# Recurrence: every projection of a group issued twice on TensorE into the same place

## The diff under test

In the helper that issues the projections of a unit, each matmul is issued a second time with the same weights, input and place in PSUM. Both start a new sum, so the second writes the same values again. The semaphore is raised by the last one, as before.

```diff
                 def project(weights, bank_n, x, due):
                     for m in due:
-                        ins = pe.matmul(slot(bank(bank_n), m), weights[:, P * m:P * m + P], x, start=True, stop=True)
+                        for _ in range(2):
+                            ins = pe.matmul(slot(bank(bank_n), m), weights[:, P * m:P * m + P], x, start=True, stop=True)
                     return ins
```

## What the kernel has to compute

```python
q, k, v = heads(h @ Wq), heads(h @ Wk), heads(h @ Wv)
drive = heads(h @ Wspike)
alpha_base = heads(silu(h @ Wau + bau) @ Wad + bad)
def step(carry, ins):
    s, mem = carry
    mem = DECAY * mem + dt
    spike = (mem > THR)                      # in value
    mem = mem - spike * THR
    alpha = sigmoid(at + asp * spike)        # 1 where no spike is active
    beta = sigmoid(bt + sum(spike * bsp))    # 0 where no spike is active
    s = s * alpha[..., None]
    pred = einsum('bhk,bhkv->bhv', kt, s)
    s = s + (beta * kt)[..., None] * (vt - pred)[:, :, None, :]
    return (s, mem), einsum('bhk,bhkv->bhv', qt, s)
```

## Baseline

| | |
|---|---|
| time, median of 3 runs | 1744.34 us (1743.28 to 1744.69) |
| profiled execution, own time | 1741.61 us |
| its span, slowest core | 1739.8 us (cores 1730.7 to 1739.8) |
| TensorE busy | 1324.4 us, 76% |
| VectorE busy | 1272.0 us, 73% |
| ScalarE busy | 884.0 us, 51% |
| GpSimd busy | 690.0 us, 40% |
| granted TensorE clock, mean of the cores | 0.780 to 0.791 |

### Profiler output for the unedited kernel

How to read it: one execution, slowest core, us unless ns; L and a number is a source line. 1 busy time by engine, 2 the same in 40 slices (tenths; PEclk the granted TensorE clock), 3 DMA queues, 4 the chain that set the end, 5 groups by cost and what they waited for, 6 DMA issues and landing times. The chain is left out here.

```text
span 1739.8 us, 54082 instructions; the slowest of 8 cores (1730.7 to 1739.8 us)
## 1 busy us (share of the span) xinstructions
PE 1324.4 (76%) x22822; PEld 962.1 (55%) x22822; DVE 1272.0 (73%) x3086; ACT 884.0 (51%) x1822; POOL 690.0 (40%) x678
## 2 busy tenths in 40 slices
PE   4235788888888888888875468888878888888885
PEld 2124666666666666666643246665646566565564
DVE  5487787777777876663212489999889999999982
ACT  4334444444444554555212236666656666666663
POOL 0324555555555655554310033344343333333320
PEclk8555766666666876877555669999999999989997
DMA  2100000000000000000001200003021020020000
GB/s 48 54 1 2 3 3 3 3 3 3 3 2 3 3 4 3 3 4 3 4 2 64 91 10 26 26 26 102 25 86 29 26 89 26 26 89 26 25 26 19
DMA packets 23362, 43.16 MB, mean 25 GB/s; under 512 B 4849, under 2 KB 15537, under 8 KB 22354
## 3 DMA queue, kind: packets, MB, share of 16 engines
q1 hardware_dynamic: 23122, 39.71, 7.5%
HBM read 22.27 MB, written 0.26 MB: 13 GB/s over the span
## 5 line engine op out<-in xcount | busy, mean ns | idle before, releaser
L1700 PE MATMUL ps<-layer_wqkv,xs 128*128 128x512 f32 x392 | 194.4, 620 | 20.2 <-POOL xs L1659 10.6
L1290 DVE TENSOR_TENSOR_SCAN ps<-small_consts,ps 128x64 f32<-128x64 f32 x512 | 149.6, 292 | 21.9 <-DVE rc_resets L1238 0.5
L1311 DVE TENSOR_TENSOR rc_state<-rc_state_decayed,ps 128x256 f32<-128x256 f32 x128 | 53.3, 416 | 140.2 <-PE ps L759 89.1
L553 POOL TENSOR_TENSOR rc_state_decayed<-rc_state,rc_p 128x256 f32<-128x256 f32 x128 | 82.8, 647 | 160.4 <-DVE rc_state L1311 159.2
L1750 PE MATMUL ps<-kt,qt 128*64 128x64 f32 x2048 | 87.2, 249 | 55.4 <-ACT kt L1872 55.4
L1271 DVE TENSOR_TENSOR ps<-rc_thresholds,ps 128x60 f32<-128x60 f32 x512 | 112.3, 219 | 12.1 <-DVE ps L1290 0.5
L1684 POOL TENSOR_TENSOR pr<-pr,rs 128x1024 f32<-128x1024 f32 x32 | 60.9, 1902 | 150.7 <-DVE rs L2026 150.7
L1750 PEld LDWEIGHTS ps<-kt,qt 128*64 128x64 f32 x2048 | 78.9, 161 | 71.5 <-issue 71.5
L1657 POOL COPY xs<-xa 64x160 f32<-64x160 f32 x33 | 10.2, 309 | 261.5 <-PE ps L1700 195.2
L1700 PEld LDWEIGHTS ps<-layer_wqkv,xs 128*128 128x128 f32 x392 | 70.0, 196 | 77.2 <-issue 63.1
L742 PE MATMUL ps<-rc_ux,rc_kd_rows 32*64 32x128 f32 x1024 | 76.3, 377 | 45.0 <-ACT rc_ur L1033 26.2
(11 more groups left out here) (320 smaller groups left out, 3791.8 us busy)
## 6 DMA issues: line engine op xcount, KB each, us to landing
vs<-vs SPq DMA_DIRECT2D x33, 384.0 KB, 3.5
layer_wqkv<-in_wqkv SPq DMA_DIRECT2D x6, 1536.0 KB, 8.1
vs<-vs SPq DMA_DIRECT2D x32, 128.0 KB, 3.6
layer_wo_pairs<-in_wo SPq DMA_DIRECT2D x6, 512.0 KB, 8.0
layer_w<-in_w SPq DMA_DIRECT2D x6, 341.0 KB, 6.8
layer_w<-in_w SPq DMA_DIRECT2D x6, 192.0 KB, 6.0
x_stream<-in_x SPq DMA_DIRECT2D x4, 256.0 KB, 7.7
gate_wff<-in_L_attn_Wff SPq DMA_DIRECT2D x3, 256.0 KB, 3.5
```

What stands on the lines that cost most here:

```text
L553: return pool.tensor_tensor(out, x, y, ALU.mult)
L1290: dve.tensor_tensor_scan(links[:, to:to + SCAN], s.ratios, links[:, link(k):link(k) + SCAN], 0.0, ALU.mult, ALU.add).then_inc(q["resets"], 1)
L1700: ins = pe.matmul(ps[:, bank0 + m, :], xs[:, j % 2, HALO:HALO + TILE], wqkv[:, l % 2, col + 512 * m:col + 512 * m + 512], start=True, stop ...
```

## Timing with the edit

Run time went up by 1.3%.

The kernel with every projection issued twice is slower by 1.3%: the ratio to the kernel before is 1.0128, 95% interval 1.0108 to 1.0148, which is 22 us of 1744.5. Its three undisturbed executions took 1765.3, 1765.6 and 1769.4 us; three more, of 1809 to 1817 us, in which the cores of one die ran at a lower granted clock than the others, are not compared.

A forecast was written before the change was run, and what follows sets the result against it. About 15 recurrence groups were taken as bound by TensorE and VectorE, neither with much room. Added work of 3.6 us against a clock gain of 3 to 4 leaned to 0.4 us lost a group, 6 in all: 1750 us, range 1718 to 1800.

The forecast's parts named there:

- The side: Whole kernel: slower, by 6 us in all; chances 0.54 slower by over 0.2%, 0.12 within 0.2%, 0.34 faster.
- two terms near 3.6 us each: Per recurrence group: 3 to 4 us gained from the clock through VectorE, against 3.6 us for 16 added projections.
- the forecast's own case of a clock that does not rise: All recurrence groups: without a clock rise, 15 x 5 us are added, giving 1815 us.
- a clock that comes back early and lets VectorE collect 3 to 4 us a group: Behind the query projections: full clock near 524 instead of 538 us, 7 us off matmul time, VectorE passing 3 to 4.
- The price of a copy: Each group's 16 added projections: 0.3 us each at full clock, 0.55 at half, 60% on the path; 3.6 us mixed.
- the way to the other side: All groups: clock above 0.85, each gaining 1.5 us net, ending at 1722 us; faster by over 0.2% had chance 0.34.

## Looking back

### Why the range held and the reasoning half missed

**The main cause.** The change made the kernel 1.3% slower because the second issues of the k and v projections stand in TensorE's queue between the matmuls of the state chain (the work that carries the recurrence's state forward, eight steps a group), in a stretch where TensorE has no idle time and mostly runs at half the clock. With k and v issued once and every other projection twice the ratio to before was 0.9994 (0.9985 to 1.0004); with only k and v twice it was 1.0211 (1.0185 to 1.0237); with all twice 1.0128. In a steady group, a period of 128 tokens without output and without q, the two steps with k and v went from 12.25 to 14.24 us, and the whole group from 44.65 to 47.60; with k and v put back they took 11.85 us and the group 45.07. Whether the place in the queue alone would have been enough, without the half clock, was not tried in steady groups.

**Direction, size and range.** The forecast was a small loss of 6 us, 1750 us in a range of 1718 to 1800. The measured loss is 22 us, about 1766 us. The side and the range held; the size was off by nearly a factor of four. Luck had a part in both. The side was a lean (0.54 slower against 0.34 faster) on a balance of two terms near 3.6 us each, of which one hardly came, and the range reached 26 us to one side and 56 to the other. It did not even hold the forecast's own case of a clock that does not rise, 1815 us as written and 1819 by its sum of 15 x 5 us on 1744.

**The step that failed: a clock that comes back early and lets VectorE collect 3 to 4 us a group.** The prediction took one group, in which the clock came back to full at 538 us, 22 us after its drive projection, and held that twice the projections would bring it back near 524, 8 us after, and turn 18 us of matmul time at half the clock, k and v among it, into 11. Its own evidence for the worth of a higher clock was smaller, 1.8 us between a group of 46.04 us at 0.68 and one of 44.25 us at 0.85. In the group of the kernel after that answers to the one it took, which starts at 535.4 us, the clock did come back early, but did not stay (windows view in steps of 2 us: busy time of TensorE, its weight loads, VectorE, ScalarE and GpSimd, then the granted clock third from the end):

```profile
540.00:542.00 2.00, 2.00 (x62) 1.59 (x62) 0.64 (x2) 1.57 (x8) 2.00 (x3) 0.72 0.00 0
542.00:544.00 2.00, 2.00 (x24) 1.75 (x22) 1.93 (x9) 0.43 (x3) 0.22 (x1) 1.00 0.00 0
544.00:546.00 2.00, 0.77 (x69) 0.63 (x64) 1.90 (x10) 1.16 (x3) 0.00 (x0) 1.00 0.04 8
546.00:548.00 2.00, 1.81 (x92) 1.60 (x93) 1.83 (x11) 0.00 (x0) 0.65 (x1) 0.98 0.00 0
548.00:550.00 2.00, 1.80 (x18) 1.18 (x17) 1.90 (x11) 1.19 (x3) 0.00 (x0) 0.50 0.01 4
...
554.00:556.00 2.00, 2.00 (x33) 1.66 (x30) 1.39 (x5) 0.86 (x3) 2.00 (x3) 0.50 0.00 0
...
558.00:560.00 2.00, 2.00 (x24) 1.32 (x22) 0.89 (x4) 0.63 (x2) 0.49 (x1) 0.96 0.00 0
```

At full speed TensorE issued the q projections and then waited for the other engines (0.77 us busy in two), then came a run of small-block matmuls, and the clock fell at 548 us, half a microsecond after the first k matmul (547.44 us). It stayed at half through the rest of k and nearly all of v, up to about 558 us, 23 us after the drive projection, as late as before. The early rise paid for the copies of q: sixteen records took 2.05 us where eight had taken 2.08. The rest of it was spent where TensorE had to wait anyway. In steady groups, which have no q, the picture is much the same, and k stands wholly at half the clock, v for the most part. This is one that starts at 440.4 us, with k from 452.66 and v from 460.06 us:

```profile
446.37:448.37 2.00, 0.72 (x48) 0.55 (x51) 1.97 (x7) 0.23 (x2) 0.76 (x1) 1.00 0.00 0
...
452.37:454.37 2.00, 2.00 (x36) 1.96 (x28) 1.90 (x11) 1.02 (x2) 0.00 (x0) 0.50 0.03 8
454.37:456.37 2.00, 2.00 (x43) 1.71 (x43) 1.53 (x8) 0.42 (x3) 1.43 (x2) 0.50 0.00 0
456.37:458.37 2.00, 2.00 (x20) 1.77 (x20) 1.93 (x5) 0.16 (x1) 1.92 (x2) 0.50 0.00 0
458.37:460.37 2.00, 2.00 (x57) 1.59 (x54) 0.85 (x2) 1.61 (x4) 2.00 (x3) 0.50 0.00 0
460.37:462.37 2.00, 2.00 (x11) 2.00 (x11) 1.07 (x5) 0.00 (x0) 2.00 (x3) 0.50 0.03 8
462.37:464.37 2.00, 2.00 (x19) 1.63 (x18) 0.55 (x3) 0.60 (x1) 0.20 (x2) 0.94 0.00 0
```

What a steady group did get back came in the step with v. In the two groups of this core whose clock averaged 0.54 and 0.55 over that step it took 6.77 and 6.74 us, in the five with 0.68 to 0.72 it took 5.30 to 5.61.

The Trainium skill, "TensorE: Matmul & The Clock Gate", What's actually happening, says that "activity releases the throttle". Read as busy time this did not come out here: from 452.37 to 462.37 us TensorE was busy without a break, full-array copies included, and stood at 0.50, so busy time in the profile was no forecast of the clock.

**The price of a copy: two errors that nearly cancelled.** The forecast charged 0.3 us for an added projection at the full clock and 0.55 us at half, with 60% of it on the path in every place, 3.6 us for the 16 copies of a group. At half the clock its own rows give less: four projections took 2.08 us and two 1.23, so one more costs 0.43 us and 16 cost 6.8 us, not 9. The share on the path depended on the place and was higher where it mattered. In the step with k the copies lengthened two runs of matmuls from 1.22 to 2.08 us each, 1.72 us in all, and 1.46 of it showed, 85%. The copies of alpha stretched their step by 0.84 us and shortened the wait behind it by 0.80, so they were nearly free: behind alpha TensorE waits for ScalarE. The drive copies cost 1.12 us over their own place and the next step, those of v 0.52 us. The net sum over a steady group was 2.95 us, with what the clock gave back already in it, against 0.4 us forecast; what was missing from the balance was the gain of 3 to 4 us.

**Where the gain was real.** A clock above 0.85 in all groups was named as the way to the other side, 1722 us. Such a clock came in some late periods only (the seven behind the steady groups, with q, output or both): one of 47.69 us at 0.79 became 46.31 us at 0.93 with 40 more records. There the step with k, at full clock and with twice the k matmuls, took 6.03 us, less than the 6.92 it took in a steady group of the kernel before, with half of them at half the clock. With the copies in the late groups alone the ratio was 1.0007 (0.9979 to 1.0035): paid for, with nothing left over. No kernel tried here was faster than the one before by more than its interval.

**Which copies raised the clock.** Those of drive, q and alpha. Added to a kernel with k and v twice, they took the ratio from 1.0211 to 1.0128 and the clock from 0.775 to 0.793 up to 0.811 to 0.824. Which of the three does it was not tried apart.

### What to carry to other kernels

In this kernel a matmul added to lift TensorE's clock was paid where it stood in the queue and returned time only where the lifted clock met a TensorE that others waited for. Look up both places in the timeline before adding one, and put it where TensorE idles; here the alpha copies, ahead of a wait for ScalarE, were nearly free. Even so, the best that such copies reached here was the time of before. Judge it step by step, not by the mean clock: here the mean rose from 0.785 to 0.82 in a kernel that lost 1.3% and in one that lost nothing.

### What the runs showed of the hardware

- The clock did not follow busy time. With a 32x32 block issued ahead of each projection TensorE was busy for 48.6 of 53.9 us and granted 0.60; with a full-array copy in its place it was busy for 39.0 of 47.3 us and granted 0.74, and with neither for 37.1 of 44.95 us and granted 0.65.
- Going from the full array to a 32x32 block and back cost about 0.27 us a pair at half the clock: a pair took 1.27 us from start to start, two of four full issues in a row 1.00 us. For the alpha projections at full clock it was 0.25 us: a pair took 0.75 us (from 411.38 to 412.13 us of the kernel with the blocks), two full issues 0.50 (four from 481.91 to 482.90 us of the kernel with every projection twice).
- A full-array copy at full clock cost a little over half of one at half clock: eight records took 1.16 us at 1.00 (at 645.13 us of that kernel) and 2.08 us at 0.50.
